# Loads of x after the index list, normalising by chunk, and scaling by head in a graph network's first part

**Trace summary.** The page is one execution under the profiler, slowest core; times in us unless marked ns, Lnnn a source line. Parts: engine busy times, 40 slices in busy tenths (PEclk is TensorE's granted clock), DMA queues, the critical chain, the costliest instruction groups (busy, mean ns, idle before and its releaser), DMA issues.

```text
span 1782.9 us, 26639 instructions
## 1 busy us (share of the span) xinstructions
PE 1409.0 (79%) x6792; PEld 1150.3 (65%) x6792; DVE 1054.2 (59%) x4273; ACT 731.3 (41%) x2109; POOL 1074.0 (60%) x864
## 2 busy tenths in 40 slices
PE   4678888888888869986887888788676754879998
PEld 3566676676776647875766666666565643547886
DVE  5566877878888756555445445544544434565235
ACT  4455566476674642423322322332222221663212
POOL 1677777777777501888888888888888881000000
PEclk9788778788787779998999999899988876999999
DMA  6544444444444301666666666666666668030000
GB/s 197 169 121 122 120 119 125 118 130 124 120 123 120 92 1 13 71 71 71 72 71 71 72 72 71 72 72 69 72 71 71 72 71 244 5 120 15 15 15 28
DMA packets 127272, 154.62 MB, mean 87 GB/s; under 512 B 22392, under 2 KB 110330, under 8 KB 127130
## 3 DMA queue, kind: packets, MB, share of 16 engines
q0 software_dynamic: 80192, 111.01, 39.0%
q1 hardware_dynamic: 43732, 38.76, 6.9%
q10 hardware_dynamic: 3206, 3.20, 0.5%
HBM read 79.73 MB, written 73.18 MB: 86 GB/s over the span
## 4 chain that ended last, share of the span: by engine, by line
PE 35%; issue 30%; DVE 14%; DMA 9%; POOL 4%; ACT 3%; DVEq 2%; POOLq 0%; ACTq 0%; SPq 0%
PE PS L1042 9%; DMA sum<-R,rowid 7%; PE PS L1241 5%; PE PS L1254 5%; DVE R L1550 5%; PE PS L1156 3%; POOL sum L591 3%; PE PS L1144 2%; PE PS L1056 2%; DMA ht<-htab,gat 2%; DVE ht L1671 2%; PE PS L997 2%; POOL ht L575 1%; PE PS L1088 1%; PE PS L1070 1%
## 5 line engine op out<-in xcount | busy, mean ns | idle before, releaser
L591 POOL DMA_INDIRECT sum<-R,rowid x416 | 646.9, 1555 | 219.4 <-issue 110.7
L575 POOL DMA_INDIRECT ht<-htab,gat x416 | 415.6, 999 | 138.9 <-issue 110.7
L1144 PE MATMUL PS<-XN,R 128*128 x832 | 243.6, 444 | 165.1 <-ACT R L806 165.1
L816 ACT ACTIVATE R<-PS 128x512 f32<-128x512 f32 x208 | 124.2, 597 | 516.8 <-DMA sum<-R,rowid 481.5
L1042 PE MATMUL PS<-ht,R 128*128 128x260 f32 x832 | 289.4, 508 | 53.9 <-DVE ht L1671 53.3
L1144 PEld LDWEIGHTS PS<-XN,R 128*128 128x128 f32 x832 | 172.4, 216 | 220.8 <-issue 194.5
L1699 DVE TENSOR_TENSOR xc<-PS,key 128x512 f32<-128x512 f32 x104 | 71.9, 692 | 340.9 <-PE PS L1088 340.9
L1042 PEld LDWEIGHTS PS<-ht,R 128*128 128x128 f32 x832 | 201.0, 254 | 110.9 <-DVE ht L1671 71.5
L735 ACT ACTIVATE ht<-ht 128x64 f32<-128x64 f32 x832 | 209.9, 334 | 3.4
L1550 DVE TENSOR_TENSOR R<-PS,R 128x260 f32 x416 | 177.7, 427 | 36.3 <-PE PS L1042 21.9
L997 PEld LDWEIGHTS PS<-qn,R 128*128 128x128 f32 x832 | 125.1, 221 | 17.6 <-issue 9.3
(11 more groups left out here) (302 smaller groups left out, 1953.2 us busy)
## 6 DMA issues: line engine op xcount, KB each, us to landing
sum<-zero SPq DMA_DIRECT2D x26, 384.0 KB
ht<-htab,gat POOLq DMA_INDIRECT x416
sum<-R,rowid POOLq DMA_INDIRECT x416, 3.8
R<-sum SPq DMA_DIRECT2D x9, 640.0 KB, 9.7
R<-in_L_ffn_W_dram SPq DMA_DIRECT2D x2, 2048.0 KB, 11.1
ht<-sum SPq DMA_DIRECT2D x6, 640.0 KB, 9.7
htab<-R SPq DMA_DIRECT2D x4, 650.0 KB, 3.6
X<-in_x_dram ACTq DMA_DIRECT2D x4, 640.0 KB, 10.7
```

Source lines behind the costliest of these rows:

```text
L575: pool.indirect_dma_start(G[j][:, u, :], None, htab, bass.IndirectOffsetOnAxis(ap=gat[j][:, u:u + 1], axis=0)).then_inc(gathered[j], 16)
L591: pool.indirect_dma_start(sum1, bass.IndirectOffsetOnAxis(ap=rowid[b % RING][:, u:u + 1], axis=0), M[b % 2][:, u, :], None, compute_op=ALU ...
L816: act.activation(M[h][:, u:u + 2, :], PS[:, 4 + u // 2, :].rearrange("p (u c) -> p u c", u=2), ACT.Copy).then_inc(s["sums_kept"], 1)
L1144: mm = pe.matmul(sum_slot(u), node_src[h][:, u, :], XN[:, ds(t[u], 1), :], start=True, stop=True)
```

**Timings so far.**

| what | value |
|---|---|
| time, median of 3 runs | 1786.47 us (1783.54 to 1789.31) |
| profiled execution: its time, its span | 1784.61 us, 1782.9 us |
| busy share of the span: PE, VectorE, ScalarE, GpSimd | 79%, 59%, 41%, 60% |
| granted TensorE clock, mean | 0.877 of full speed |
| gathers by source: count, busy, mean of one, idle before | 416, 415.6 us, 999 ns, 138.9 us |
| chain that ended last, shares of the span | PE 35%, issue 30%, DVE 14%, DMA 9%, POOL 4%, ACT 3% |
| table loads of ScalarE ahead of the gathers | 2 of 1.28 us |

**Reference program.**

```python
x = x + _L0_gnn_ref(_layernorm(x), stack([src, dst]), W, att_src, att_dst, ...)
x = x + _L0_ffn_ref(_layernorm(x)[None], ...)[0]
x = x + _L1_gnn_ref(_layernorm(x), src, dst, edge_weight, ...)
x = x + _L1_ffn_ref(_layernorm(x)[None], ...)[0]

def gat_layer(x, src, dst, W, att_src, att_dst, bias):   # 50000 edges and a loop at every node
    h = (x @ W).reshape(n, H, F)                          # H = 4 heads of F = 64
    a_src = jnp.sum(h * att_src[None], axis=-1)
    a_dst = jnp.sum(h * att_dst[None], axis=-1)
    e = leaky_relu(a_src[src] + a_dst[dst], 0.2)
    ex = jnp.exp(e - m[dst])                              # m: maximum over the edges of dst
    denom = segment_sum(ex, dst)
    out = segment_sum(h[src] * (ex / denom[dst])[..., None], dst)
    return out.reshape(n, H * F) + bias
```

**Modification.** Loads: only chunk 0 of x is asked for at once (ScalarE's queue); SyncE asks for dst first, then W and the attention vectors, and for chunk 1, src, the edge weights and the other chunks once all of dst has landed. GpSimd makes the identity matrix and the iota before its other constants. VectorE normalises chunk 0 before the index work, forms the attention columns in one product and one reduction instead of four of each, and does the index work while it waits for roots; chunks 1 and 2 get statistics and roots of their own. ScalarE copies src and the edge weights into the records after chunk 0's tiles, and takes each later root right before it normalises that chunk. The order of tiles moves from the second chunk of the projection to the third, and the exponent's table load ahead of the last chunk's normalising. The subtraction of the tile base from got moves behind the logits, and the exponent ahead of the copies of the turned fields. The start of A, one VectorE product of 128x6400, becomes 25 tiles of four products of 128x64 (one for each head): 14 tiles on VectorE (5 before, 9 after the first matches) and 11 on ScalarE after its second copy of a turned match; the first addition waits for all.

```diff
-NORMS = ((0, 1), (1, 3), (3, NC))
+NORMS = ((0, 1), (1, 2), (2, 3), (3, NC))
...
+DVE_SELF = (5, 14)
...
-        ftmp = R2[:, NT * MSG - 2 * D:NT * MSG].rearrange("p (j c) -> p j c", j=2)
+        ftmp = R2[:, NT * MSG - 2 * KD * D:NT * MSG].rearrange("p (k j c) -> p k j c", k=KD, j=2)
...
+            def x_chunk(c):
+                sp.dma_start(X[:, c * TC:(c + 1) * TC, :], nodes(x[c * CW:(c + 1) * CW, :])).then_inc(x_in[c], 16)
+
+            whole_rows(dst, dstI, 0, "dst_in")
+            whole_rows(dst, dst_nextI, 1, "dst_in")
             sp.dma_start(wext[:, :, 0:D], g0_W.rearrange("(k p) n -> p k n", p=P)).then_inc(s["watt_in"], 16)
             sp.dma_start(rows[:, ATS, :], on_all(g0_as.rearrange("h f -> (h f)"))).then_inc(s["watt_in"], 16)
             sp.dma_start(rows[:, ATD, :], on_all(g0_ad.rearrange("h f -> (h f)"))).then_inc(s["watt_in"], 16)
-            for pair, q in ((((dst, dstI, 0), (dst, dst_nextI, 1)), "dst_in"), (((src, srcI, 0), (edge_weight, ewI, 0)), "src_in")):
-                for a, t, at in pair:
-                    sp.dma_start(t[:, 0:GROUPS - 1, :],
-                                 a[at:at + full * P].rearrange("(g p e) -> p g e", p=P, e=P)).then_inc(s[q], 16)
-                sp.wait_ge(s["idx_clear"], 4)
-                for a, t, at in pair:
-                    sp.dma_start(t[0:rest, GROUPS - 1, :],
-                                 a[at + full * P:at + (full + rest) * P].rearrange("(p e) -> p e", e=P)).then_inc(s[q], 16)
-                    sp.dma_start(t[rest:rest + 1, GROUPS - 1, 0:LAST - at],
-                                 a[at + (full + rest) * P:E].rearrange("(p e) -> p e", p=1)).then_inc(s[q], 16)
+            sp.wait_ge(s["idx_clear"], 4)
+            last_rows(dst, dstI, 0, "dst_in")
+            last_rows(dst, dst_nextI, 1, "dst_in")
+            sp.wait_ge(s["dst_in"], 16 * 6)
+            x_chunk(1)
+            whole_rows(src, srcI, 0, "src_in")
+            whole_rows(edge_weight, ewI, 0, "src_in")
+            last_rows(src, srcI, 0, "src_in")
+            last_rows(edge_weight, ewI, 0, "src_in")
+            x_chunk(2)
+            x_chunk(3)
+            sp.dma_start(X[:, NT - TC:NT - 1, :], nodes(x[(NT - TC) * P:(NT - 1) * P, :])).then_inc(x_in[NC - 1], 16)
+            sp.wait_ge(s["dve"], 1)
+            sp.dma_start(X[0:TAIL, NT - 1, :], x[(NT - 1) * P:N, :]).then_inc(x_in[NC - 1], 16)
...
             pool.memset(ident[:, :], 1.0).then_inc(s["ones_set"], 1)
+            pool.wait_ge(s["ones_set"], 1)
+            pool.affine_select(out=ident[:, :], in_=ident[:, :], compare_op=ALU.is_equal, fill=0.0, base=0,
+                               pattern=[[-1, P]], channel_multiplier=1).then_inc(s["ident_set"], 1)
+            pool.iota(iota[:, :], pattern=[[1, P]], base=0, channel_multiplier=0,
+                      allow_small_or_imprecise_dtypes=True).then_inc(s["iota_set"], 1)
             pool.memset(lower[:, :], 1.0).then_inc(s["ones_set"], 1)
...
-            pool.affine_select(out=ident[:, :], in_=ident[:, :], compare_op=ALU.is_equal, fill=0.0, base=0,
-                               pattern=[[-1, P]], channel_multiplier=1).then_inc(s["ident_set"], 1)
...
-            pool.memset(small[:, 2:3], EPS).then_inc(s["const_set"], 1)
             pool.memset(rec[:, :, :, 3], 0.0).then_inc(s["rec_ready"], 1)
-            pool.iota(iota[:, :], pattern=[[1, P]], base=0, channel_multiplier=0,
-                      allow_small_or_imprecise_dtypes=True).then_inc(s["iota_set"], 1)
...
-            for c in range(NC - 1):
-                act.dma_start(X[:, c * TC:(c + 1) * TC, :], nodes(x[c * CW:(c + 1) * CW, :])).then_inc(x_in[c], 16)
-            act.dma_start(X[:, NT - TC:NT - 1, :], nodes(x[(NT - TC) * P:(NT - 1) * P, :])).then_inc(x_in[NC - 1], 16)
-            act.wait_ge(s["dve"], 1)
-            act.dma_start(X[0:TAIL, NT - 1, :], x[(NT - 1) * P:N, :]).then_inc(x_in[NC - 1], 16)
+            act.dma_start(X[:, 0:TC, :], nodes(x[0:CW, :])).then_inc(x_in[0], 16)
             act.preload_act_table(ACT.Sqrt)
-            act.wait_ge(s["src_in"], 16 * 6)
-            act.activation(rec[:, :, :, 0], srcI, ACT.Copy).then_inc(s["rec_ready"], 1)
-            act.activation(rec[:, :, :, 2], ewI, ACT.Copy).then_inc(s["rec_ready"], 1)
 
             def norm_std(g):
-                std(NORMS[g][0] * TC, NORMS[g][1] * TC, False)
+                lo, hi = NORMS[g][0] * TC, NORMS[g][1] * TC
+                stds[0] += 1
+                act.wait_ge(s["dve"], 2)
+                act.wait_ge(s["var_ready"], stds[0])
+                act.activation(rstd[:, lo:hi], var[:, lo:hi], ACT.Sqrt, bias=small[:, 2:3]).then_inc(s["std_ready"], 1)
 
...
             norm_std(0)
             norm_tiles(DVE_NORMS, TC, 0)
+            act.wait_ge(s["src_in"], 16 * 6)
+            act.activation(rec[:, :, :, 0], srcI, ACT.Copy).then_inc(s["rec_ready"], 1)
+            act.activation(rec[:, :, :, 2], ewI, ACT.Copy).then_inc(s["rec_ready"], 1)
             turned(0, "px_read", "px_ready", pxt[0])
             norm_std(1)
             norm_tiles(TC, 2 * TC, 1)
             for i in range(NC):
                 for u in range(TC):
-                    if i == 1 and u == 3:
-                        norm_std(2)
                     if u == 3 and i < NC - 1:
                         turned(i + 1, "px_read", "px_ready", pxt[(i + 1) % 2], (s["proj_done"], i * TC) if i else None)
                     act.wait_ge(s["proj_done"], i * TC + u + 1)
                     act.activation(HN[:, i * TC + u, :], PS[:, 3 + u, 0:MSG + HEADS], ACT.Copy).then_inc(s["proj_kept"], 1)
+                if i < 2:
+                    norm_std(i + 2)
+                if i == 2:
+                    act.preload_act_table(ACT.Exp)
                 if i + 2 < NC:
-                    norm_tiles((i + 2) * TC, (i + 3) * TC, 1 if i == 0 else 2)
-
+                    norm_tiles((i + 2) * TC, (i + 3) * TC, min(i + 2, len(NORMS) - 1))
+
+            act.wait_ge(s["shift_ready"], 2)
+            act.activation(exs[:, :, :], zb[:, :, :], ACT.Exp).then_inc(s["exs_ready"], 1)
             for f, to in enumerate((srcT, dloc, ewT)):
                 act.wait_ge(s["fields_turned"], f + 1)
                 act.activation(to[:, :], PS[:, f, 0:ITEMPAD], ACT.Copy).then_inc(s["fields_kept"], 1)
-            act.preload_act_table(ACT.Exp)
-            act.wait_ge(s["shift_ready"], 2)
-            act.activation(exs[:, :, :], zb[:, :, :], ACT.Exp).then_inc(s["exs_ready"], 1)
 
             def stage_gather(b, j):
 
@@ -676,6 +697,11 @@
                 stage_gather(j, j)
             keep_spread(0, 0)
             keep_spread(1, 1)
+            for t in range(DVE_SELF[1], NT):
+                for h in range(HEADS):
+                    last = act.activation(A[:, t, h * FH:(h + 1) * FH], HN[:, t, h * FH:(h + 1) * FH], ACT.Copy,
+                                          scale=exs[:, t, h:h + 1])
+                last.then_inc(s["self_set"], 1)
...
-            pe.wait_ge(s["const_set"], CONSTS)
-
-            pe.wait_ge(s["begin_counted"], 1)
-            pe.matmul(PS[:, 7, 16:16 + NT], ones[:, :], ties[:, 0, 0:NT], start=True, stop=True).then_inc(s["begin_known"], 1)
+            def count_begins():
+                pe.wait_ge(s["const_set"], CONSTS)
+                pe.wait_ge(s["begin_counted"], 1)
+                pe.matmul(PS[:, 7, 16:16 + NT], ones[:, :], ties[:, 0, 0:NT], start=True, stop=True).then_inc(s["begin_known"], 1)
...
-                pe.wait_ge(s["proj_kept"], TC)
+                pe.wait_ge(s["proj_kept"], 3 * TC - 1)
...
-                    mm = pe.matmul(PS[:, 7, 64 + j * 32:64 + j * 32 + NT], col.to_broadcast([NT, P]), perm_mat[0:NT, :],
+                    mm = pe.matmul(PS[:, 6, 64 + j * 32:64 + j * 32 + NT], col.to_broadcast([NT, P]), perm_mat[0:NT, :],
...
             pe.wait_ge(s["ident_set"], 1)
             turn_x(0)
-            pe.wait_ge(s["wext_ready"], 4)
+            pe.wait_ge(s["wext_ready"], 1)
             for i in range(NC):
                 pe.wait_ge(s["px_ready"], i + 1)
                 for u in range(TC):
                     if u == 3 and i < NC - 1:
                         turn_x(i + 1)
                     if i == 1 and u == 1:
+                        pe.wait_ge(s["proj_kept"], TC)
+                        count_begins()
+                    if i == 2 and u == TC - 1:
                         order_tiles()
                     if i:
                         pe.wait_ge(s["proj_kept"], (i - 1) * TC + u + 1)
-                    if i == 0 and u == TC - 1:
+                    if i == 1 and u == TC - 1:
                         pe.wait_ge(s["begin_kept"], 1)
-                    if i == 1 and u == TC - 1:
+                    if i == 3 and u == 3:
                         pe.wait_ge(s["perm_kept"], 1)
                     for k in range(KD):
                         mm = pe.matmul(PS[:, 3 + u, 0:MSG + HEADS], pxt[i % 2][:, k, u * P:(u + 1) * P], wext[:, k, :],
...
-            def scales(lo=0, hi=NT):
```

(127 more changed lines are left out.)

**Effect.** New time over old: 0.9969, so close to no change.

| | kernel before | changed kernel |
|---|---|---|
| time, median of 11 runs each | 1786.55 us (1782.94 to 1790.17) | 1780.49 us (1778.48 to 1784.28) |
| ratio, with its 95% interval | | 0.9969 (0.9958 to 0.9981) |
| span of the profiled execution | 1782.9 us | 1777.2 us |
| gathers: busy, mean of one, idle before | 415.6 us, 999 ns, 138.9 us | 412.6 us, 992 ns, 138.5 us |

What follows compares the result with a forecast made beforehand. Up to the first gathers a chain of short steps, not bandwidth, was taken to bound the kernel. Earlier projections 7 us, less 5 given back, plus 3 from the freed gather make 5 us: 1781.5 us, range 1775 to 1788.

Steps and rivals of the forecast that it cites:

- the earlier start: Start of kernel: chunk 0 asked for alone and normalised first, projections begin at 20 us, not about 27.2; 7 us gained.
- the freed gather: First gather, 7.79 us beside a VectorE product: split by head frees about 6 us of GpSimd, about 3 us gained.
- the identity matrix: Start of kernel: ready at 14.65 us, it sets the start of the projections once chunk 0 comes first.
- The give-back within the projections: Projections: roots, moved table load, later tile order and PE's waits cost 5 us; projections end about 2 us earlier.
- From the projections to the first gather: After the projections: subtracting the tile base after the logits costs 1.1 us, against 1.28 saved by the moved load.
- the moved subtraction: After the logits: subtracting the tile base there costs 1.1 us.
- the moved table load: Before the last chunk's normalising: a load of 1.28 us, part of the give-back there, saved after the projections.
- the later order: Projections: tile order worked out a chunk later, one of the parts of the 5 us given back.
- 44 scalings: ScalarE, 0.25 us each: 11 us ahead of its first weights, so the first sum starts no earlier.

**Why the prediction was right in sum, and which of its steps were not.**

The main cause of the gain is the first gather of GpSimd. In the kernel before it took 7.79 us, held by one VectorE product of 6.81 us that multiplies two tensors in SBUF; after the change it takes 1.29 us. With this split alone, on the kernel before, the time was 1778.1 us (ratio 0.9962, 0.9947 to 0.9976), which is all of the changed kernel's gain (1780.49 us, 0.9969, 0.9958 to 0.9981). With everything but the split it was 1787.66 us (1.0009, 0.9999 to 1.002), no gain. The prediction was 1781.5 us, 0.28% faster, within 1775 to 1788. Its sum was right and its terms were not: it had 2 of the 5 us come from the earlier start and 3 from the freed gather, where the earlier start brought nothing and the gather all. That the sum came out is luck, as misses of either sign made up for each other.

- **The earlier start: right, and larger.** The prediction put the projections at 20 us; they begin at 17.67 instead of 27.21. It took the identity matrix at 14.65, as before; the matrix came at 11.4, because GpSimd stood 9.53 us ahead of the instruction that makes it instead of 12.34. Four short GpSimd instructions fewer come ahead of that wait, 0.45 us in all; why the wait is shorter is not shown.
- **The give-back within the projections: right in kind, and larger.** The prediction set 5 us against 7 and had the projections end about 2 us earlier. They gave back 7.7 of 9.5 us, and the last copy begins 1.84 us earlier. The third chunk cost most: its last copy came 10.56 us after the second's (33.75 to 44.31), where 6.02 had been enough. These lines of the changed kernel's timeline show one part of it (start, duration, engine, instructions, idle time before):

```profile
41.79 0.40 PE L961 MATMUL PS<-perm_mat,own 25*128 25x25 f32 x2 [2.14 <-issue]
...
42.56 1.71 PE L989 MATMUL PS<-wext,xt 128*128 128x264 f32 x4
...
44.07 4.01 PE L989 MATMUL PS<-wext,xc 128*128 128x264 f32 x12
```

TensorE stands 2.14 us before the tile order, which now comes between two groups of the third chunk. The table of windows (stretch and its length; busy time and count of PE, PE's loads, VectorE, ScalarE, GpSimd; granted clock, DMA share, GB/s) shows the second part, first the kernel before and then the changed one:

```profile
40.00:45.00 5.00, 4.74 (x24) 3.79 (x23) 4.48 (x18) 4.74 (x11) 1.03 (x1) 1.00 0.39 136
```

```profile
40.00:45.00 5.00, 3.21 (x13) 2.62 (x14) 2.04 (x10) 0.98 (x4) 0.00 (x0) 0.80 0.65 205
```

The granted clock there is 0.80 of full speed, a mean between the two levels, where the kernel before had 1.00. Twelve matmuls of one form take 4.01 us, against 2.83 before. Further parts are the root that now stands before the normalising (0.8 us, from 34.04 to 34.83) and the table load of 1.28 us before the last chunk.

- **From the projections to the first gather: the step that failed.** The prediction weighed the moved subtraction (1.1 us) against the moved table load (1.28) and found no loss. From the start of the last copy to the first gather it took 5.19 us before and 8.37 after, 3.2 us more. The subtraction of each item's tile base now stands behind the logits, which end at 58.75 us, and waits for rows that land at 58.9, about 4 us later than before (54.6) and behind the end of the projections. The chain of waits of the changed kernel shows the way (start, duration, what ran):

```profile
47.01 2.45 POOL R L582
...
49.77 2.16 POOL R L582
...
53.63 5.30 DMA R<-etab,item_rowI
58.96 1.09 DVE R L1563
60.05 0.14 issue
60.19 2.81 PE PS L998 x12
```

The later tile order turned into a wait at the end of its branch: the rows come after the logits are done, so it is the rows that hold the first gather. The prediction had charged the later order to the projections only. With the order two matmul groups earlier and the subtraction put back ahead of the logits, the rows landed 2.26 us sooner and the first gather began at 62.31 us instead of 64.58; the time, 1778.44 us, could not be told from 1780.49.

- **The freed gather: right, and counted at half its size.** The prediction counted 3 of the 6 us that it saw blocked, because the part of the split that goes to ScalarE, 44 scalings (10.59 us, 11 foretold), would delay the first weights. They do: the first weights come at 79.55 us, 1.39 later than before. But the first gathers do not wait for weights. GpSimd fills the ring of four batches meanwhile, and first needs a sum for its 17th gather; that begins at 85.36 without a wait, as the first sum has ended at 84.24 (80.53 and 3.71 us). So 6.5 us arrive at GpSimd, less the 1.34 by which its first gather starts later: 5.2 us.
- **Why they reach the end.** From the second gather to the last, 541.5 us pass before and 541.3 after. GpSimd paces this phase with 0.95 us for most gathers and 0.30 between; only eight pauses before and four after are longer than 0.36 us, none ahead of the 217th gather. That the pair agrees to 0.2 us is chance: with the split alone these 541 us were 538.7, and from the last gather to the end of the span the six profiled kernels took 1166.7 to 1172.8 us. That the gain reaches the end is shown by the medians.

What holds the gather is the kind of operation. Cut into 25 products of the same kind, the stretch of 8.45 us held one gather for 9.44 us, and the time was 1787.61 us. The 56 scalings of one tensor by a column, in a stretch of 9.49 us, left the gathers beside them at 0.94 to 0.97 us. (They are 14 of the 25 tiles; the other 11 went to ScalarE, and no run kept all 25 on VectorE.) The later gathers of the kernel before show the same with short instructions of about one length. L1671 multiplies two tensors in SBUF (the rows by their weights), L1550 adds a tensor in PSUM to one in SBUF:

```profile
96.43 0.68 DVE L1671 TENSOR_TENSOR ht<-ht 128x512 f32<-128x512 f32 x1
96.58 1.36 POOL L575 DMA_INDIRECT ht<-htab,gat  x1 [0.30 <-issue]
...
98.03 0.43 DVE L1550 TENSOR_TENSOR R<-PS,R 128x260 f32 x1
98.24 0.94 POOL L575 DMA_INDIRECT ht<-htab,gat  x1 [0.30 <-issue]
```

In that trace 57 gathers began while such a product had 0.15 us or more to run. They took 1.01 to 1.42 us, and each ended 0.81 to 0.83 us after the product. The 131 that began during such an addition took 0.94 or 0.95 us. Beside the long product the end comes as late: 0.84 us after it in the kernel before (71.03 and 70.19).

The Trainium skill, SBUF — State Buffer, section Who interferes with whom, says that a VectorE instruction with two SBUF inputs contends with a GpSimd instruction that reads SBUF, and that the one that comes second is held until the first has finished. The trace agrees that the two contend (7.79 us beside the product, 0.97 us without it), and for the later gathers on who is held: the 81 with which such a short product began at the same time or up to 0.94 us later took 0.94 or 0.95 us. By the recorded starts it differs for the first gather, which had begun 0.14 us before the product (63.24 and 63.38) and was held all the same. Starts on GpSimd are rough in this profile, so which of the two came first there stays open. The 25 short products, which follow each other without a gap, let the gather through at no end between them. The same section reports a probe in which such a product did not stall a DMA issued by GpSimd; here it did, and the measurement decides.

**What to carry to other kernels.**

Where GpSimd issues the DMAs that pace a phase, look at the duration of every issue: one that is eight times its neighbours has met something, here a product on VectorE, and another kind of operation for the same work gave that time back. The small holds count too: the 57 gathers above lost 11.6 us in all, which this change left as it was. An earlier start is worth what reaches the first wait of the engine that sets the pace; follow each branch that it waits for, as a step moved off one branch may become the end of another. When a sum comes out right, check its terms: here a gain counted at half (3 us for 6.5) and a loss not counted (3.2 us) made up for each other.

**What was not expected of the hardware.**

- A run of 25 VectorE products of two SBUF tensors, 0.34 us apart without a gap, kept one GpSimd gather waiting for 9.44 us. A run of longer products does not always do so: beside the products that add the bias (1.49 us each, also without a gap) the four fetches of rows took 2.45, 2.16, 1.10 and 1.09 us in the changed kernel, and the second and third ended 0.82 us after the product that was running when they began, though the next had started. What makes the difference is not shown.
- VectorE scalings of 128x64 by a column (56 in 9.49 us, 0.17 us each) and GpSimd's gathers do not disturb each other: 20 scalings with no gather beside them took 3.34 us, 0.17 us each as well.
- Products of two SBUF tensors may not be the only ones to hold a gather: the first gather of the changed kernel, with 1.29 us, began while VectorE converted the tile numbers from PSUM (0.68 us from 64.26), and ended 0.93 us after that. Two such cases stand in the traces (the other took 1.44 us), too few to show it.
